# Own step tables for each engine, four PSUM banks for one head, and the y sums of the second layer on GpSimd

### What is the reference?

```python
xn = _layernorm(x, axis=-1)
s = _L0_attn_ref(xn, ...)
g = _silu(_L0_ffn_ref(xn, ...))
x = x + s * g
xn = _layernorm(x, axis=-1)
s = _L1_attn_ref(xn, ...)
g = _silu(_L1_ffn_ref(xn, ...))
x = x + s * g
```

```python
dA = jnp.exp(d_t[..., None] * A)
s = s * dA + (d_t * u_t)[..., None] * B_t[:, :, None, :]
y_t = jnp.einsum('bhdn,bhn->bhd', s, C_t)
```

```python
h = jax.nn.silu(g) * u
expert_out = jnp.einsum('ebsf,efh->ebsh', h, w_down)
out = jnp.einsum('ebsh,bse->bsh', expert_out, cw)
```

### What does the change do?

The first pair's head of the second layer gets one table of slots for each engine, and its results go to four PSUM banks in turn. The first two gate products of the second layer are issued in the last slots of the first. The 16 scatters are issued four to a slot in slots 0 to 3, and the blocks run from slot 12 and not 22; the gathers and gates behind them move too. In the second layer all additions of y are made on GpSimd, into one buffer for each half, and VectorE reads that buffer; the identity matmuls are gone. The bank that they used takes every second up projection from unit 6 on. The rows of B and C lie side by side in memory, so that one broadcast reads one contiguous row, and the wait for their store stands ahead of the load instead of behind the store.

```diff
-HEAD1 = {6: "stat1", 7: "var1", 9: "xn", 11: "xnT", 12: "logits", 13: "lmax", 14: "lexp xi0 xs0",
-         16: "row0", 17: "soft1 xi1 xs1", 19: "soft2", 20: "soft3", 21: "cwT", 22: "dt0", 23: "z0 sz0 rest0",
-         24: "row1 less0", 25: "z1 sz1", 26: "dt1", 27: "rest1", 28: "less1", 29: "ln xr", 30: "del0", 31: "dec0"}
+PE10 = {4: "xnT", 7: "logits xi0", 8: "xi1", 9: "z0", 10: "z1", 13: "row0", 14: "row1", 16: "dt0", 17: "dt1", 18: "cwT"}
+ACT10 = {3: "xn", 5: "xnT", 9: "lexp", 11: "xs0 xs1 sz0 sz1", 14: "row0", 15: "row1", 17: "dt0", 18: "dt1", 19: "cwT", 20: "hand",
+         22: "ln", 28: "xr", 29: "dec0"}
+DVE10 = {0: "stat1", 1: "var1", 2: "xn", 8: "lmax", 11: "soft1", 12: "soft2", 13: "soft3", 19: "rest0", 20: "rest1",
+         22: "low", 25: "del0"}
+POOL10 = {1: "var1", 20: "less0", 21: "less1"}
+BANK_OF10 = dict(xnT=7, logits=7, xi0=2, xi1=3, z0=1, z1=7, row0=2, row1=3, dt0=1, dt1=7, cwT=2)
...
-SCATTER_AT = list(range(NT))
-UP_AT = [22 + 4 * b for b in range(BLOCKS)]
+SCATTER_AT = [k // 4 for k in range(NT)]
+UP_AT = [12 + 4 * b for b in range(BLOCKS)]
...
-GATHER_AT = [86, 91, 95, 112]
-TANH_AT = [91, 95, 99, 116]
-GATE_AT = [92, 96, 109, 118]
-GATED_AT = [92, 96, 109]
+GATHER_AT = [76, 84, 92, 112]
+TANH_AT = [81, 89, 98, 117]
+GATE_AT = [83, 91, 101, 119]
+GATED_AT = [84, 92, 109]
...
+def up_bank(u):
+
+    return Y_BANK if u >= LATE and u % 2 == 0 else UP_BANK
...
-        rows_out = sig("rows_out", 32, 32 * J1)
+        rows_out = [sig("rows_out0", 32, 32), sig("rows_out1", 0, 32)]
...
+        def head_bank(j, name):
+
+            return bank[BANK_OF10[name] if first_pair(j) else HEAD_BANK]
...
-                src = crow[(g // N) % 2, 0:1, :, g % N, :]
-                sp.dma_start(cb_pair(g), src.to_broadcast((128, 2, T))).then_inc(cb0_in[CB_OF[g]].sem, 16)
+                src = crow[(g // N) % 2, 0, g % N:g % N + 1, :, :].rearrange("n k t -> n (k t)")
+                sp.dma_start(cb_pair(g).rearrange("p k t -> p (k t)"), src.to_broadcast((128, 2 * T))).then_inc(cb0_in[CB_OF[g]].sem, 16)
...
-                if layer == 1:
-                    sp.wait_ge(rows_out.sem, rows_out.at1(j, 32 * (m + 1)))
...
                 dve.wait_ge(kept_ready.sem, kept_ready.at1(i, 1))
-                v.tensor_tensor(yT[:, m, :], xd[:, m, :], bank[Y_BANK][:, :], ALU.add).then_inc(yT_ready.sem, 1)
+                v.tensor_tensor(yT[:, m, :], xd[:, m, :], product[:, m, :], ALU.add).then_inc(yT_ready.sem, 1)
...
-            def multiply1(at, c):
-
+            def multiply1(i, c):
+
+                at = in1(i)
+                m, k = divmod(c, N)
                 pool.wait_ge(state_ready.sem, at(state_ready, c + 1))
                 pool.wait_ge(cb_in[c % ROWS].sem, at(cb_in[c % ROWS], 32 * (c // ROWS + 1)))
-                e = c // PAIR
                 cs = CB[:, c % ROWS, 0, :]
-                if c % PAIR == 0:
-
-                    pool.wait_ge(summed.sem, at(summed, max(e - PRODS + 1, 0)))
-                    p.tensor_tensor(product[:, e % PRODS, :], state[:, c % RING, :], cs, ALU.mult).then_inc(state_used.sem, 1)
+                if k == 0:
+
+                    if i == 0:
+                        pool.wait_ge(summed.sem, summed.at1(0, 0))
+                    else:
+                        pool.wait_ge(yT_ready.sem, yT_ready.at1(i - 1, m + 1))
+                    p.tensor_tensor(product[:, m, :], state[:, c % RING, :], cs, ALU.mult).then_inc(state_used.sem, 1)
                 else:
-                    pool.wait_ge(group_ready.sem, at(group_ready, e))
+                    pool.wait_ge(group_ready.sem, at(group_ready, m))
                     p.tensor_tensor(addend, state[:, c % RING, :], cs, ALU.mult).then_inc(state_used.sem, 1)
                     pool.wait_ge(state_used.sem, at(state_used, c + 1))
-                    ins = p.tensor_tensor(product[:, e % PRODS, :], product[:, e % PRODS, :], addend, ALU.add)
-                    if c % PAIR == PAIR - 1:
+                    ins = p.tensor_tensor(product[:, m, :], product[:, m, :], addend, ALU.add)
+                    if k == N - 1:
                         ins.then_inc(group_ready.sem, 1)
                     else:
                         step(ins)
...
-            def sum_entry(i, e):
-                if e == 0:
-
-                    pe.wait_ge(s_read.sem, s_read.at1(i, 0))
-                    pe.wait_ge(gated.sem, gated.at1(i, 0))
-                if e == N // PAIR:
-                    pe.wait_ge(yT_ready.sem, yT_ready.at1(i, 1))
-                pe.wait_ge(group_ready.sem, group_ready.at1(i, e + 1))
-                k = e % (N // PAIR)
-                t.matmul(bank[Y_BANK][:, :], ident[:, :], product[:, e % PRODS, :], start=(k == 0), stop=(k == N // PAIR - 1)).then_inc(summed.sem, 1)
...
+                if s in FIRST_GATES:
+                    gate1(0, FIRST_GATES.index(s))
...
-                pe.wait_ge(hid_ready.sem, hid_ready.at1(i, u))
-                t.matmul(bank[UP_BANK][:, :], wu[:, e, 128 * f:128 * f + 128], xw[:, e % 2, :], start=True, stop=True).then_inc(up_ps.sem, 1)
+                if up_before(u) is None:
+                    pe.wait_ge(hid_ready.sem, hid_ready.at1(i, 0))
+                else:
+                    pe.wait_ge(hid_ready.sem, hid_ready.at1(i, up_before(u) + 1))
+                if u == LATE:
+                    pe.wait_ge(s_read.sem, s_read.at1(i, 0))
+                    pe.wait_ge(gated.sem, gated.at1(i, 0))
+                t.matmul(bank[up_bank(u)][:, :], wu[:, e, 128 * f:128 * f + 128], xw[:, e % 2, :], start=True, stop=True).then_inc(up_ps.sem, 1)
```

More of the change, by code:

```diff
@@ L88 @@
 XW_SLOT = 30
+FIRST_GATES = [125, 127]
 CH0 = [UNITS * i + (2 * c if i < PAIRS - 1 else int(1.5 * c)) for i in range(PAIRS) for c in range(N)]
@@ L98 @@
 PRODS = 2
-PAIR = 4
-ENTRIES = C1 // PAIR
-SUMS1 = [max(CHUNKS1[PAIR * e + PAIR - 1] + SUM_LAG1, LATE + 1) for e in range(ENTRIES)]
 FINISH_Y0 = CHUNKS1[N - 1] + SUM_LAG1 + 1
@@ L173, with bank_order @@
 BANK0 = "xin z dt row".split()
-BANK1 = [s for s in steps(HEAD1) if s in "xnT xi0 xi1 logits z0 z1 cwT row0 dt0 row1 dt1".split()]
+BANK1 = "xnT logits xi0 row0 xi1 cwT dt0 z0 row1 z1 dt1".split()
+BANK10 = list(BANK_OF10)
+def bank_order(j):
+    return BANK10 if j == 0 else BANK1
 STREAM = [item for e in range(E) for item in ([EXTRA[e]] if e in EXTRA else []) + list(range(FT * e, FT * e + FT))]
@@ L190, in stream_before, with up_before @@
     earlier = [k for k in items if stream_bank(k) == bank and STREAM.index(k) < at]
+    return earlier[-1] if earlier else None
+def up_bank(u):
+    return Y_BANK if u >= LATE and u % 2 == 0 else UP_BANK
+def up_before(u):
+    earlier = [k for k in range(u) if up_bank(k) == up_bank(u)]
     return earlier[-1] if earlier else None
@@ L444, in use1 @@
         def use1(signal, j, step):
-            return signal.sem, signal.at1(j, BANK1.index(step) + 1)
+            return signal.sem, signal.at1(j, bank_order(j).index(step) + 1)
         def in0(i):
@@ L454, in extra_bank @@
         def extra_bank(j, name):
-            return bank[HEAD_BANK if first_pair(j) else stream_bank(name)][:, :]
+            return bank[BANK_OF10[name] if first_pair(j) else stream_bank(name)][:, :]
+        def head_bank(j, name):
+            return bank[BANK_OF10[name] if first_pair(j) else HEAD_BANK]
         def first_pair(j):
@@ L512, in load_cb1 @@
                 for h in range(2):
[L513 to L514 removed]
+                    src = crow[j % 2, m, N * h + n:N * h + n + 1, :, :].rearrange("n k t -> n (k t)")
+                    dst = CB[64 * h:64 * h + 64, c % ROWS, :, :].rearrange("p k t -> p (k t)")
+                    sp.dma_start(dst, src.to_broadcast((64, 2 * T))).then_inc(cb_in[c % ROWS].sem, 16)
             def send_rows(j, layer, m):
@@ L520, in send_rows @@
                 for k, at in enumerate((0, 64)):
-                    sp.dma_start(crow[j % 2, m, k, 0:count, :], rows[at:at + count, m, :]).then_inc(rows_out.sem, 16)
-                if layer == 1:
-                    sp.wait_ge(rows_out.sem, rows_out.at1(j, 32 * (m + 1)))
+                    sp.dma_start(crow[j % 2, m, 0:count, k, :], rows[at:at + count, m, :]).then_inc(rows_out[m].sem, 16)
             def load_block(b):
@@ L545, in load_cw @@
                     sp.wait_ge(xw_ready.sem, xw_ready.at1(j, e - CWR + 1))
+                if e == 0:
+                    sp.wait_ge(cw_out.sem, cw_out.at1(j, 16))
                 src = cwrow[j % 2, e:e + 1, :].to_broadcast((128, T))
@@ L593, in _ @@
                     load_gate(e)
-                for step in now(HEAD1 if i == PAIRS - 1 else ACT0, u):
+                for step in now(ACT10 if i == PAIRS - 1 else ACT0, u):
                     if step == "row":
@@ L602, in _ @@
                     load_residual(0, 0)
-                for j in now(GATE_AT[:PAIRS - 1], s - 2):
+                for j in now(GATED_AT, s - 3):
                     send_out(j, 0)
                     load_residual(j + 1, 0)
-                if s == GATE_AT[0] + 4:
```

(74 more changed lines are left out.)

24 lines of the change are left out of this document (12 added, 12 removed).

### What did one profiled run look like?

One profiled execution on the slowest core, in us unless ns is written; L12 is line 12 of the kernel. 1 busy time (PEld: TensorE's weight loads), 2 busy tenths in 40 slices (PEclk: granted clock), 3 DMA queues, 4 the chain that ended last, 5 costly groups with the idle time before them and its releaser, 6 DMA issues. The chain is left out here.

```text
span 770.8 us, 8087 instructions
## 1 busy us (share of the span) xinstructions
PE 626.0 (81%) x1974; PEld 330.0 (43%) x1974; DVE 564.1 (73%) x899; ACT 461.3 (60%) x724; POOL 513.7 (67%) x419
## 2 busy tenths in 40 slices
PE   4455699899445874899989799997899998989995
PEld 2211476677112423454434445443554443535442
DVE  6577567758658845977777977676888677888983
ACT  6834375665523457856676755776584768575650
POOL 3378346445467634777776796787688686799983
PEclk9557799999856895999999999999999999999999
DMA  8376887897687626686656597665486675498960
GB/s 251 92 204 184 260 276 247 321 311 231 175 249 217 185 60 160 174 206 167 158 145 169 140 221 179 151 151 156 135 187 177 159 192 148 127 218 212 208 165 14
DMA packets 95792, 142.24 MB, mean 185 GB/s; under 512 B 8353, under 2 KB 37089, under 8 KB 95745
## 3 DMA queue, kind: packets, MB, share of 16 engines
q1 hardware_dynamic: 92560, 130.74, 64.1%
q0 software_dynamic: 3184, 10.98, 3.9%
HBM read 133.23 MB, written 8.45 MB: 184 GB/s over the span
## 5 line engine op out<-in xcount | busy, mean ns | idle before, releaser
L832 DVE TENSOR_TENSOR_SCAN state<-decay,bank 128x512 f32<-128x512 f32 x128 | 155.9, 1218 | 8.2 <-issue 0.4
L1776 PE MATMUL bank<-xw,wu 128*128 128x512 f32 x256 | 139.8, 628 | 27.1 <-DVE hid L946 26.7
L1136 POOL TENSOR_TENSOR product<-state,CB 128x512 f32<-128x512 f32 x96 | 123.1, 1282 | 52.1 <-DVE state L832 49.4
L946 DVE TENSOR_TENSOR hid<-sg,bank 128x512 f32<-128x512 f32 x128 | 85.9, 671 | 69.9 <-PE bank L1776 66.7
L1459 ACT ACTIVATE sg<-bank 128x512 f32<-128x512 f32 x128 | 75.3, 597 | 102.3 <-PE bank L1687 88.8
L1786 PE MATMUL bank<-hid,wd 128*128 128x512 f32 x256 | 133.1, 602 | 0.0
L1138 POOL TENSOR_TENSOR product<-product 128x512 f32<-128x512 f32 x96 | 124.3, 1295 | 7.5
L1706 PE MATMUL bank<-product,early 128*128 128x512 f32 x128 | 83.4, 749 | 46.7 <-POOL product L1150 46.7
L825 DVE TENSOR_TENSOR bank<-bank,CB 128x512 f32<-128x512 f32 x128 | 88.7, 693 | 12.8 <-DMA CB<-crow 11.7
L1776 PEld LDWEIGHTS bank<-xw,wu 128*128 128x128 f32 x256 | 43.8, 192 | 108.8 <-issue 59.5
L1396 ACT ACTIVATE decay<-delta,negA 128x510 f32<-128x510 f32 x128 | 82.1, 709 | 2.2 <-DVE delta L798 1.8
(11 more groups left out here) (215 smaller groups left out, 1009.7 us busy)
## 6 DMA issues: line engine op xcount, KB each, us to landing
CB<-crow SPq DMA_DIRECT2D x256, 256.0 KB, 5.0
CB<-crow SPq DMA_DIRECT2D x44, 512.0 KB, 6.4
cwb<-cwrow SPq DMA_DIRECT2D x32, 256.0 KB, 5.5
szm<-crow SPq DMA_DIRECT2D x11, 512.0 KB, 7.3
cwb<-crow SPq DMA_DIRECT2D x9, 512.0 KB, 7.1
xw<-Wg_dram SPq DMA_DIRECT2D x8, 256.0 KB, 7.6
wu<-Wu_dram SPq DMA_DIRECT2D x8, 256.0 KB, 7.3
wd<-Wd_dram SPq DMA_DIRECT2D x8, 256.0 KB, 7.5
```

The lines of the kernel that those rows point to most:

```text
L832: v.tensor_tensor_scan(state[:, c % RING, :], decay[:, PLACE[c], :], drive, 0.0, ALU.mult, ALU.add).then_inc(state_ready.sem, 1)
L946: v.tensor_tensor(hid[:, u % 2, :], sg[:, PLACE[u], :], bank[UP_BANK][:, :], ALU.mult).then_inc(hid_ready.sem, 1)
L1136: p.tensor_tensor(addend, state[:, c % RING, :], cs, ALU.mult).then_inc(state_used.sem, 1)
L1776: t.matmul(bank[UP_BANK][:, :], wu[:, e, 128 * f:128 * f + 128], xw[:, e % 2, :], start=True, stop=True).then_inc(up_ps.sem, 1)
```

### How fast was the old version?

| | us |
|---|---|
| median of 3 runs | 777.18 |
| lowest and highest | 770.21, 777.67 |
| the profiled execution | 772.59 |
| its span | 770.8 |
| busy in the span: TensorE | 626.0 (81%) |
| VectorE | 564.1 (73%) |
| GpSimd | 513.7 (67%) |
| ScalarE | 461.3 (60%) |

### What was predicted before the run?

The prediction took TensorE as nearest to its limit in the second layer. It summed 777 - 20 (removed sums) - 4 (second bank) - 15 (layer boundary) - 1 (earlier scatters and blocks) = 737 us, range 720 to 760 us.

### Did it help?

Run time went down by 3.8%.

The changed kernel takes 746.41 us (median of 4 runs, 743.2 to 749.45) beside 776.51 us for the kernel before. The ratio is 0.9618, with a 95% interval of 0.9556 to 0.968, so it is 3.8% faster. The profiled execution took 749.45 us, the longest of the four, with a span of 747.4 us.

What follows compares the result with a forecast made beforehand.

Steps and rivals of the forecast that it cites:

- the 64 sums of y: Second layer, TensorE: sums of y through the identity, matmuls 0.43 us apart, worth about 27 us of TensorE, which the change removes.
- The 20 us taken off: Second layer: removing the sums of y from TensorE was to shorten the kernel by 20 us.
- 4 us for the second bank: Second layer: giving every second up projection its own bank from unit 6 was to save 4 us.
- It has room: Second layer: GpSimd, idle 32.5 us before its products, was to absorb 24 more additions, 31 us in all.
- The estimate of 98 us: GpSimd's products, additions, weighings and smaller operations in a second-layer pair: about 98 us of a pair lasting about 117 us.
- The 15 us of the 24 us: Layer boundary, VectorE's scans stopped from 277.45 to 301.31 us: most hides under the last pair's scans; 15 us gain counted.
- The 1 us for earlier scatters and blocks: Earlier scatters and blocks only move work, as the wait at the first block should move with them; 1 us gain.
- The slower rival: GpSimd's 16-deep addition chain delays states, bunched scatters and gathers cost 12 us, TensorE gives nothing back: 790 us; slower by over 1%: 0.05.

### Why was the prediction right, and where its steps were wrong?

The prediction was 737 us in a range of 720 to 760 us, and 746.41 us was measured. The direction and the range hold, but the sum holds in part by luck, by errors that cancel. It had 24 us for the y part (all additions of y on GpSimd, and the freed bank for every second up projection), 16 us for the schedule (the new head of the second layer and the earlier slots) and nothing for the layout of the B and C rows. With the old row layout put back into the changed kernel it took 754.8 us: the change without its new row layout gave about 21 us (775.49 us for the kernel before beside it) and not 40 us.

The main cause of the gain lies in two parts. The new row layout alone on the kernel before took 14.4 us off (775.64 to 761.22 us). The y part alone, with a few moved waits and loads, took 11.9 us off (to 763.72 us). Both together, with head and slots as before, gave 751.33 us. Taken one after another the parts are 14.4, 9.9 and, for head and slots, 751.33 - 746.41 = 4.9 us; the intervals of the last two ratios (0.9621 to 0.9751 and 0.9556 to 0.968) overlap. Taken out of the finished kernel, the row layout was worth 8.4 us (754.8 us) and the y part 7.9 us (754.34 us). In what follows, the four pairs of sequences go through the second layer one after another, and beside each pair but the last runs the head of the next. Hid is VectorE's product, which frees the bank of an up projection and feeds the down projection.

1. The row layout was not in the sum at all. This is the step that failed most. It was taken for a detail of addressing. One state's B and C rows were two pieces of 2 KB, and every partition fetched both; side by side they are one piece of 4 KB. 320 loads, of which 256 serve 64 partitions and 64 serve 128, make 256 x 64 + 64 x 128 = 24,576 packets fewer, and the counts of packets differ by 24,578 (95,792 to 71,214). With the new layout alone the second layer's loads landed in 4.1 us instead of 5.0 us, and VectorE's waits for rows fell from 11.7 to 6.2 us in the second layer and from 5.4 to 0.8 us in the first. The loads lie on a loop: GpSimd's product frees the buffer, the queue issues the load, VectorE's drive waits for it. These waits shrank by 10 us in all, while the two traced executions lie 12.2 us apart (772.59 and 760.34 us); how the rest comes about is open. The Trainium skill, "DMA: Bandwidth & Descriptors", section "SWDGE vs HWDGE vs iDMA", gives a packet as preferably up to 4096 B, in its table on DMAs issued from GpSimd. These loads are issued from SyncE's queue, and their packet counts agree with one packet for a run of that size.

2. That the 64 sums of y are worth about 27 us of TensorE's work is right. With the sums put back into the changed kernel TensorE was busy 27.2 us longer after the first 40 us (605.2 against 578.0 us). The 20 us taken off the time for them, and 4 us for the second bank, were mis-sized: together they gave 11.9 us alone, moved waits included, and 7.9 us when undone in the changed kernel (754.34 to 746.41 us).

3. "It has room", said of GpSimd, failed for the last pair, and is part of why. The estimate of 98 us of work a pair was exact (98.01 us busy), but it was set against a pair of 117 us. The pairs beside a head took 119 to 122 us before, and the last one, with no head beside it, took 90 us. There the additions made GpSimd the limit: 95.5 us in the changed kernel, 88.9 us with the sums back on TensorE, and 83.4 us with the additions left out. The first three pairs gained 4 to 6 us each from the whole change, not even the 6.9 us of TensorE's sums in a pair (16 of 0.43 us). The chain that ended last in the changed kernel shows GpSimd's part. In the stretch from 636 to 745 us GpSimd's products and additions (L1161, L1163) make 45% of the chain and the loads of rows 12%; this is from its course in the last pair (start us, us, what):

```profile
679.61 1.30 POOL product L1163
680.98 1.27 POOL product L1161
682.34 1.26 POOL product L1163
683.68 1.29 POOL xw L1220
...
708.23 1.29 POOL xw L1220
709.51 1.25 POOL product L1161
711.27 4.20 DMA CB<-crow
716.33 1.23 DVE state L856
717.58 1.26 POOL product L1161
```

Multiplication and addition follow each other on GpSimd with gaps of under 0.1 us. Where this piece of the chain leaves GpSimd, it goes over the load of rows, which can only start when GpSimd has freed the buffer. The waits in this pair (636 to 732 us) say the same from the other side (us in total, times, longest us), the last line from the view of the DMA queue:

```profile
PE bank L1813 <- DVE hid L969: 12.3, 12, 2.1
DVE bank L849 <- DMA CB<-crow: 9.0, 11, 1.4
...
POOL product L1161 <- DVE state L856: 5.1, 3, 2.4
...
SPq L540 <- POOL product L1161: 47.1, 24, 3.7
```

With the additions left out, GpSimd's products waited for VectorE in their turn in the last pair (627 to 710 us):

```profile
POOL product L1162 <- DVE state L856: 28.6, 22, 3.9
```

In the changed kernel TensorE waits for VectorE, VectorE for the rows, the rows for GpSimd, and GpSimd for little. The Trainium skill, "GPSIMD Engine Reference", section "Engine selection", has two-input elementwise work on GpSimd about twice as slow as on VectorE. This trace agrees: 1.30 us for an addition there (L1163), 0.69 us for a two-input operation of the same size on VectorE (L849), though that one has an operand in PSUM.

4. The 4 us for the second bank are neither shown nor ruled out. With one bank for all up projections the kernel took 750.81 us, 4.4 us more in the median with overlapping intervals; in the traces the second layer took 442.7 us with one bank and 442.5 us with two, from its first scan to its last. What the step missed is that the wait for hid did not go away: it was 23.2 us at the up projection before, and 12.4 us there and 12.3 us at the down projection after.

5. The 15 us of the 24 us at the boundary between the layers: the gap between the scans did close, from 25.1 to 14.0 us, so the mechanism was right there. The size of what it is worth was wrong. The prediction says that the head's work has to be done elsewhere, but its 15 us are more than the gap gave (11.1 us), and the stage before it got longer. With the old head put back the first layer's scans took 4.4 us less, with old head and old slots 6.8 us less, though the gap was 24.5 and 26.8 us. By the medians putting the head back cost nothing (744.9 us). Whether the new head is worth nothing or the 6 us that these traces leave it stays open.

6. The 1 us for earlier scatters and blocks, which "only move work", is in line with the 2.2 us that the median rose when their old slots alone were put back (748.64 us); that is within the spread. In the trace the bunched scatters cost time at once (the seventh scan starts at 69.7 us instead of 59.1 us), and it is regained by the 33rd scan (154.4 us, before 155.2 us).

7. The slower rival (790 us, GpSimd's additions holding back the states in every half of a pair) did not come about, but GpSimd as the limit did, in the last pair only.

### What carries over to other kernels?

Price every line of a diff that touches a transfer in a loop: fusing two 2 KB rows into one of 4 KB took 14.4 us off a kernel of 776 us, with no schedule changed. When work moves from one engine to another, set the receiving engine's new total against the shortest stage that it runs in, not against the usual one. A gap that closes in a trace is not a gain until the stage before it has been measured too; of two parts that are each undone singly, also run both undone: here that showed that the schedule was worth about 5 us and that the gain had to lie elsewhere.

### What did the runs show of the hardware?

Replicated loads of 256 KB landed in 4.1 us (median) when each partition fetched one run of 4 KB, and in 5.0 us when it fetched two of 2 KB; those of 512 KB in 5.1 and 6.4 us. The bytes were the same.

TensorE's granted clock over the first 40 us reads 0.76 in the kernel before and 1.00 in the changed one, yet the same 62 matmuls took 17.56 us before and 20.75 us in the changed kernel, and the four of 512 columns that read xt took 0.88 us each before and 1.13 us in the changed kernel. So in this opening stretch the figure alone does not tell how fast TensorE ran; the durations do. It does not go with the change either: over all eleven traces it is 0.76 to 0.78 in six and 1.00 in five, and the new row layout alone has 1.00, while the changed kernel with old head and slots has 0.76. The first scan started at 39.6 to 40.8 us in the six and at 40.1 to 41.5 us in the five.
